# Seven dense batches in place of six in a graph kernel's first pass, with a new cost in the plan

## The edit

`DB`, the number of dense batches, goes from 6 to 7. The dense part then covers 196 tiles (49 groups) in place of 168 (42 groups), and the number of steps `S1`, one gathered group each, goes from 154 to 147. The plan's cost of a count goes from 1.0 to 1.3, beside 1.3 for a feature group and 0.16 for a piece, so that the plan counts a tile as dearer than it did.

```diff
-DB, BT, SPAN = 6, 28, 13
+DB, BT, SPAN = 7, 28, 13
 DT = DB * BT
 DG = DT // TPG
 S1 = NG - DG
...
-MLP_COST, COUNT_COST, PIECE_COST, ADDS = 1.3, 1.0, 0.16, 4
+MLP_COST, COUNT_COST, PIECE_COST, ADDS = 1.3, 1.3, 0.16, 4
```

## What the kernel has to compute

```python
# layer 0: normalised sum over neighbours; x stands for the node rows
h = x @ W
norm = deg_inv_sqrt[src] * deg_inv_sqrt[dst]          # self loops included
x = layernorm(x + segment_sum(norm[:, None] * h[src], dst, N) + b)
# layer 1: attention over edges
message = (x @ w_src + b_src)[src] + (x @ w_dst)[dst]
rad_w = silu(silu(edge_attr_32 @ w1 + b1) @ w2 + b2) @ w3 + b3
message = (message * edge_weight1 * rad_w) @ w_sep + b_sep
alpha, value = split_per_head(message)                # 8 heads, 16 + 16
score = (smooth_leaky_relu(alpha) * alpha_dot).sum(-1)
out = segment_sum(value * segment_softmax(score, dst), dst, N)
x = layernorm(x + out @ w_proj + b_proj)
```

## Where the time went without the edit

| what | before |
|---|---|
| the profiled execution's own time, us | 2229.27 |
| its span, us | 2227.6 |
| first gather of pass 1 in the chain of waits starts at, us | 113.16 |
| first matmul of the stage behind pass 1 (L774) in the chain starts at, us | 923.87 |
| PE (TensorE matmul) busy, us | 1843.3 (83%) |
| POOL (GpSimd) busy, us | 1446.6 (65%) |
| DVE (VectorE) busy, us | 1177.1 (53%) |
| ACT (ScalarE) busy, us | 830.4 (37%) |
| mean granted TensorE clock, share of full | 0.899 |

### Its profile

One profiled execution on the slowest core, in us unless ns is written; L12 is line 12 of the kernel. 1 busy time (PEld: TensorE's weight loads), 2 busy tenths in 40 slices (PEclk: granted clock), 3 DMA queues, 4 the chain that ended last, 5 costly groups with the idle time before them and its releaser, 6 DMA issues.

```text
span 2227.6 us, 46697 instructions
## 1 busy us (share of the span) xinstructions
PE 1843.3 (83%) x13052; PEld 1391.3 (62%) x13052; DVE 1177.1 (53%) x2820; ACT 830.4 (37%) x1993; POOL 1446.6 (65%) x1514
## 2 busy tenths in 40 slices
PE   4578989899899999865788889889899898998704
PEld 3466767667677767663466666667666666676603
DVE  8954343444444342454555655556556655565237
ACT  0154343433434342342344444434444444444123
POOL 1077777777777777247777777777777777775010
PEclk9968989999999989677999999989999999999557
DMA  3256666666666666436555556555555555554001
GB/s 92 74 157 199 196 184 198 192 198 196 199 198 199 194 197 198 109 111 171 161 160 159 164 152 167 159 150 167 160 158 166 158 164 161 153 166 113 1 3 59
DMA packets 246674, 343.11 MB, mean 154 GB/s; under 512 B 67868, under 2 KB 120028, under 8 KB 246428
## 3 DMA queue, kind: packets, MB, share of 16 engines
q1 hardware_dynamic: 201628, 248.32, 36.3%
q0 software_dynamic: 44800, 91.84, 17.7%
HBM read 273.91 MB, written 65.88 MB: 153 GB/s over the span
## 4 chain that ended last, share of the span: by engine, by line
PE 39%; POOL 24%; issue 13%; DVE 10%; DMA 5%; DVEq 3%; ACT 2%; POOLq 1%; SPq 1%; ACTq 0%
POOL gath L581 24%; PE psum L740 6%; PE psum L701 5%; PE psum L723 5%; PE psum L826 3%; PE psum L715 3%; PE psum L710 3%; PE psum L819 2%; PE psum L811 2%; PE psum L814 2%; DMA ea_row<-in_ea_row 2%; DVEq L1226 2%; PE psum L828 1%; DVE lo_hot L1088 1%; PE psum L805 1%
## 5 line engine op out<-in xcount | busy, mean ns | idle before, releaser
L581 POOL DMA_INDIRECT gath<-ms_tab,src_i x784 | 793.4, 1012 | 239.5 <-issue 235.5
L581 POOL DMA_INDIRECT gath<-g_tab,src_i x616 | 600.5, 975 | 297.1 <-issue 179.4
L1030 ACT ACTIVATE pre<-psum,b_alpha 128x512 f32<-128x512 f32 x196 | 134.7, 687 | 516.9 <-PE psum L811 516.9
L814 PEld LDWEIGHTS psum<-w_value,msg 128*128 128x128 f32 x1568 | 213.3, 197 | 101.3 <-issue 101.3
L1217 DVE SCALAR_TENSOR_TENSOR mrad<-psum,b,ea_row 128x512 f32<-128x512 f32 x196 | 147.0, 750 | 229.0 <-PE psum L701 202.5
L1422 DVE SCALAR_TENSOR_TENSOR act_a<-tanh,pre 128x512 f32<-128x512 f32 x196 | 135.7, 692 | 237.8 <-ACT tanh L1031 235.7
L819 PE MATMUL psum<-act_a,a_rows 128*112 128x512 f32 x392 | 214.1, 629 | 22.5 <-DVE act_a L1422 22.3
L826 PE MATMUL psum<-onehot,wval 128*128 128x42 f32 x1568 | 206.6, 284 | 11.9 <-ACT acc L1023 9.1
L826 PEld LDWEIGHTS psum<-onehot,wval 128*128 128x128 f32 x1568 | 202.9, 202 | 15.4 <-issue 11.5
L811 PE MATMUL psum<-msg,w_alpha 128*128 128x512 f32 x392 | 212.5, 625 | 0.0
L814 PE MATMUL psum<-w_value,msg 128*128 128x128 f32 x1568 | 212.2, 280 | 0.0
(11 more groups left out here) (240 smaller groups left out, 2782.8 us busy)
## 6 DMA issues: line engine op xcount, KB each, us to landing
dst_row<-in_dst_row SPq DMA_DIRECT2D x198, 256.0 KB
ea_row<-in_ea_row SPq DMA_DIRECT2D x196, 256.0 KB
rad_tab<-mrad SPq DMA_DIRECT2D x196, 256.0 KB
mrad<-rad_tab SPq DMA_DIRECT2D x196, 256.0 KB
attr<-in_attrT SPq DMA_DIRECT2D x196, 64.0 KB
gath<-ms_tab,src_i POOLq DMA_INDIRECT x784
gath<-g_tab,src_i POOLq DMA_INDIRECT x616
md_win<-md_tab SPq DMA_DIRECT2D x196, 31.5 KB
```

Of the source, the lines that this page charges most:

```text
L581: pool.indirect_dma_start(gath[:, n % R, t, :], None, tab, bass.IndirectOffsetOnAxis(src_i[:, at:at + 1], 0)).then_inc(sems[n % R], 16)
L814: last = mm(ps[:, 3, t * P:t * P + P], msg[:, j, t * P:t * P + P], w_value[:], start=True, stop=True)
L1030: af(pre[:, 1 - j, :], ps[:, 2, :], ACT.Identity, bias=b_alpha[:])
```

## A guess before measuring

GpSimd's one-at-a-time gathers were taken to bound pass 1. Removing 28 saves 35 us, 10 to 15 us more waiting for TensorE takes some back, and 20 us is kept: 2209 us, range 2190 to 2234 us.

## Measured

Run time went up by 1.8%.

| | before | after |
|---|---|---|
| median, us | 2227.9 (2225.9 to 2232.2, 4 runs) | 2265.8 (2261.9 to 2281.6, 4 runs) |
| ratio, 95% interval | | 1.0182, 1.0139 to 1.0224 |
| the profiled execution's own time, us | 2229.27 | 2281.64 |
| its span, us | 2227.6 | 2279.9 |
| last window add of pass 1 (L1267) starts at, us | 922.2 | 969.5 |

The change made the kernel slower by 1.8%, 38 us by the medians. The profiled execution is the longest of the four; in it pass 1 ends 47 us later, 47 of the 52 us between the two spans. It is 16 us above the median, so sums read from its trace run high beside differences of medians.

A forecast was written before the change was run, and what follows sets the result against it.

The forecast's parts named there:

- GpSimd's gathers bound pass 1 before the change, and 28 fewer save 35 us: Pass 1: GpSimd issues one gather per 1.265 us; removing seven of 154 groups, 28 gathers, saves 35 us.
- a step of pieces costs TensorE 6.1 us, 1.0 above GpSimd's 5.06: Pass 1, TensorE: 20 pieces, 1.33 feature groups and a window sum take 6.1 us; a batch's seven steps fall 7 us behind.
- a step of counts costs at most 4.6 us, and the eleven steps of counts win back what the pieces lost: Pass 1, TensorE: count steps take at most 4.6 us, below GpSimd's 5.06; eleven recover the roughly 7 us lost per batch.
- four gather buffers absorb what is left, so that only 10 to 15 us more are waited for TensorE: Pass 1, GpSimd: four buffers (20 us) mostly absorb a batch's 7 us lag; TensorE waits grow 10 to 15 us.
- The way to the other side, 2245 us: Pass 1: buffers absorb nothing, count steps already full; fifty piece steps cost 50 us against 35 saved; chance of slower 0.17.
- The plan's cost: Pass 1 plan: by its constants a step takes some 20 pieces in place of 14, or 2.5 counts in place of 2.3.

## Looking back

### Why the prediction was wrong

Pass 1 runs in steps. In each GpSimd gathers four tiles, 4 x 1.265 = 5.06 us, and TensorE has beside its other work either counts (two matmuls for a tile) or pieces (the matmuls that sum a dense batch of 28 tiles). In the seven steps after a batch's last piece VectorE adds its sums, four in a step, so these adds lie beside the counts of the next batch.

The main cause of the slowdown is these dense adds of VectorE, in a pass in which the seventh batch had lifted the steps of pieces above GpSimd's pace, from 5.11 to 6.00 us. Each of the 196 adds reads its place into a register first, which makes 0.17 us of work hold VectorE for about 0.85 us. Four stand in a step; TensorE waits behind them: in one step of the trace it waited 2.45 us and then ran at a granted clock of 0.50. With the register loads of the adds left out and all else as changed, the kernel took 2191.4 us, against 2265.8 us as changed and 2226.9 us before: 74 us less than the former, 35 us less than the latter. The pieces had a part that is not small: with 48 of each batch's 147 left out and all adds kept, it took 2213.4 us. Whether fewer pieces help six batches too was not run.

- *Step: GpSimd's gathers bound pass 1 before the change, and 28 fewer save 35 us.* Right as a reading of the kernel before. After the change the gathers no longer set the pace: GpSimd waited 117.0 us for TensorE, in place of 17.6. The saving showed once the adds were out of the way: with three of four adds left out, seven batches took 2180.7 us and six 2204.1 us, 23 us apart, not 35; where the other 12 us went is open.
- *Step: a step of pieces costs TensorE 6.1 us, 1.0 above GpSimd's 5.06.* Right: 6.00 us, mean of 55 steps, from 5.11 before. With 48 of 147 pieces of each batch left out it was 5.09 us and the kernel took 2213.4 us, 52 us less than changed, as much as those matmuls cost (336 x 0.155).
- *Step: a step of counts costs at most 4.6 us, and the eleven steps of counts win back what the pieces lost.* This is the step that failed. The 4.6 us were TensorE's own work. The 30 such steps without adds took 4.68 us, close to it. But in 42 steps the four adds of the last batch lie beside the counts, and these took 6.56 us. They were 1.5 us over GpSimd's pace where they should have been under it, 42 x 1.5 = 63 us. With three of four adds left out they took 4.51 us, and the kernel was 85 us faster. The trace of before already had it: its 35 steps of that kind took 6.16 us. The prediction summed TensorE's row and GpSimd's and had no term for VectorE, whose busy share in the pass was 43%.
- *Step: four gather buffers absorb what is left, so that only 10 to 15 us more are waited for TensorE.* Wrong, as it hung on the step before it: the wait grew by 99 us, from 17.6 to 117.0. Buffers can only even out what other steps win back. Before, steps of pieces were 3 us over GpSimd's pace in sum and steps with adds 39, and the 34 steps of counts at 4.46 us won back 20; leaving out three of four adds gained only 23 us (2226.9 to 2204.1). After, pieces were 52 us over and steps with adds 63, against 11 won back, and the same edit gained 85 us.
- *The way to the other side, 2245 us: the round trip of a count's matmuls and its copy on ScalarE fills the steps of counts.* That the buffers would absorb too little is what came, and the 50 us that it put on the pieces were 52; but the steps of counts were not filled by this round trip, which was untouched where the adds were left out, and there the steps took 4.51 us. The time was 21 us above its 2245 us.
- *The plan's cost.* With the count's cost in the plan at 1.3 and six batches the kernel took 2227.3 us, as before; with seven batches and the old cost of 1.0 it took 2274.5 us. The seventh batch is what slows the kernel.

No run parts the adds' price into TensorE's waits and its lower clock. By the traces both have a part: in the 42 steps with counts and adds TensorE stood idle for 51 us and had the half clock for 90 us, and with three of four adds left out for 16 us and not at all. By the estimate from a window sum at either clock (0.98 and 1.77 us) that is 35 us of waits and 40 us of clock, of the 86 us by which these steps shrank. Over the pass the granted clock was 0.90 before the change and after it, and 0.96 with the adds left out. One place shows the two together. From 291 to 294.38 us TensorE stood mostly idle behind four adds; in the 11.62 us after that it was busy throughout at a granted clock of 0.50. From 300 to 600 us the clock was 0.89, and 1.00 with three of four adds left out, with 1893 and 2191 matmuls done. The Trainium skill, "TensorE: Matmul & The Clock Gate", section "HAM oscillation — how this bites in real kernels", tells of a kernel in which TensorE's waits for data throw the following burst of matmuls back to the slower clock. This trace agrees: the 0.50 came behind a wait of 2.45 us, here for VectorE.

### What to carry to other kernels

Work that is moved off a bound engine lands on all the engines that serve it, so add up each of them by kind of step, also one with a low busy share: VectorE was 43% busy in the pass and held TensorE up. Measure the length of a step by kind in the trace before (the distance between two instructions that come once a step); here 6.16 us beside 5.06 was there to be read. A small instruction whose place is loaded into a register costs that load too, here 0.68 us of idle time beside 0.17 us of work. Here it cost little while the other steps ran at the bound or under it, and much once they did not.

The Trainium skill, "Perfetto Trace Analysis", section "Optimizing Scalar/DVE Operations", allows for an engine that is not saturated and yet causes bubbles on others. The run in which the dense adds went to fixed places, without their register loads, is such a case: VectorE's busy share of the span was 53% in the changed kernel and 54% in that run, with 74 us between them.

### What the runs showed of the hardware

- In the changed kernel a VectorE add placed by a register that is loaded just ahead of it starts about 0.85 us after the one before (291.07 and 291.92 us), of which 0.17 us are work. The load and its register operations take 0.51 us of the rest (medians of 196). With fixed places four adds take 1.06 us together.
- Behind 3.38 us in which TensorE was busy for 0.88 us, its granted clock was 0.50 over the next 11.62 us, though it was busy all the time. Eight matmuls of the feature product (L701) took 1.23 us there and 0.72 us a few microseconds earlier.
